# Attention with a gated output on eight cores: first tiles loaded in pieces, and x and the gate transposed as four-byte words on TensorE

## The diff under test

The first five tiles of x are loaded, and waited for, in four pieces each. VectorE normalises each tile in two halves. TensorE transposes x as f32 words of two bf16 neighbours, 16 pieces a tile instead of 32, and ScalarE's copy takes the two halves of the words apart; the host reorders the rows of the weights to match. The identity is loaded in f32 by SyncE and cast by VectorE. Before the turns of the first two tiles TensorE multiplies the identity by itself. The order of the turns and value blocks of the first tiles is new, and `value` waits for one quarter of the copies at a time. The gate is transposed by TensorE in two f32 pieces at the last step of its block, into an unused part of bank 7, and copied by ScalarE; the DMA transposition is gone. In the last head the gate's matmuls are spread one step shorter.

```diff
@@ plan
-                spread([f0 + b], list(range(base + (0, 10, 24, 38)[b], base + (10, 24, 38, 52)[b])))
+                spread([f0 + b], list(range(base + (0, 9, 23, 37)[b], base + (9, 23, 37, 51)[b])))
@@ buffers
-        ych = [b16(36352 + 1024 * i, 512) for i in range(4)]
+        yft = [b16(36352 + 1024 * i, 512) for i in range(3)]
+        yc = b16(39424, 512)
-        yfeat = b16(50688, 512)
+        yps = bank[7][:, 256:512]
+        id32, m32f = f32(51200, 128), f32(61952, 128)
@@ gpsimd
             def x_load(t):
-                e.dma_start(out=xs[t % 3], in_=xb[128 * t:128 * t + 128, :]).then_inc(s_x[t % 3], 16)
+                if t < NPT:
+                    for q in range(4):
+                        e.dma_start(out=xs[t % 3][:, 1024 * q:1024 * q + 1024],
+                                    in_=xb[128 * t:128 * t + 128, 1024 * q:1024 * q + 1024]).then_inc(s_xp[t][q], 16)
+                else:
+                    e.dma_start(out=xs[t % 3], in_=xb[128 * t:128 * t + 128, :]).then_inc(s_x[t % 3], 16)
             x_load(0)
-            e.dma_start(out=c_id[:], in_=i128).then_inc(s_id, 16)
-            e.dma_start(out=c_m32[:], in_=m32).then_inc(s_m32, 16)
             x_load(1)
@@ sync
+            e.dma_start(out=id32, in_=i128).then_inc(s_id, 16)
+            e.wait_ge(s_tr, 12)
+            e.dma_start(out=m32f, in_=m32).then_inc(s_m32, 16)
...
-                for g in GATE_Y.get(st, ()):
-                    e.wait_ge(s_y, g + 1)
...
-                    e.dma_start_transpose(out=ych[g % 4].rearrange("p (t c) -> p t c", c=128), in_=yfeat).then_inc(s_yt, 16)
@@ vector
+            e.wait_ge(s_id, 16)
+            e.tensor_copy(c_id[:], id32).then_inc(s_idc, 1)
             for t in range(NT):
...
                 for i in range(8):
+                    if t < NPT and i % 2 == 0:
+                        e.wait_ge(s_xp[t][i // 2], 16)
                     e.bn_stats(bst[:, 6 * i:6 * i + 6], x[:, 512 * i:512 * i + 512])
...
-                e.tensor_scalar(x, x, rsd, nmr, ALU.mult, ALU.add).then_inc(s_xn, 1)
+                e.tensor_scalar(x[:, :2048], x[:, :2048], rsd, nmr, ALU.mult, ALU.add).then_inc(s_xn, 1)
+                e.tensor_scalar(x[:, 2048:], x[:, 2048:], rsd, nmr, ALU.mult, ALU.add).then_inc(s_xn, 1)
@@ vector, gate_y
-                if g >= 1:
-                    e.wait_ge(s_yt, 16 * g)
-                e.scalar_tensor_tensor(out=yfeat, in0=tbuf, scalar=1.0, in1=ubuf,
+                if g >= 3:
+                    e.wait_ge(s_yt, g - 2)
+                half = lambda a: a.rearrange("p (two c) -> p two c", two=2)
+                e.scalar_tensor_tensor(out=yft[g % 3].rearrange("p (c two) -> p two c", two=2),
+                                       in0=half(tbuf), scalar=1.0, in1=half(ubuf),
                                        op0=ALU.add, op1=ALU.mult).then_inc(s_y, 1)
@@ scalar
-                    e.copy(xn4[:, tb, 8 * i:8 * i + 8, c0:c0 + 128],
-                           bank[i][:].bitcast(BF16).rearrange("p (fc c) -> p fc c", c=128)).then_inc(s_tev, 1)
+                    e.copy(xn4[:, tb, 8 * i:8 * i + 8, c0:c0 + 128].rearrange("p (g two) c -> p g two c", two=2),
+                           bank[i][:].bitcast(BF16).rearrange("p (g c two) -> p g two c", g=4, two=2)).then_inc(s_tev, 1)
...
+                if n % 16 == 15 and 0 <= n < 64 * NH:
+                    u = n // 16
+                    e.wait_ge(s_yt, u + 1)
+                    if u >= 1:
+                        e.wait_ge(s_avf, u)
+                    e.copy(yc.rearrange("p (two g c) -> p two g c", two=2, g=2),
+                           yps.bitcast(BF16).rearrange("p (g c two) -> p two g c", g=2, two=2)).then_inc(s_yc, 1)
@@ tensor, turn
-                e.wait_ge(s_xn, t + 1)
                 for i in range(4):
+                    if i % 2 == 0:
+                        e.wait_ge(s_xn, 2 * t + i // 2 + 1)
...
-                    for j in range(8):
-                        fc = 8 * i + j
-                        mm = e.transpose(pt[:, 128 * j:128 * j + 128], xs[t % 3][:, 128 * fc:128 * fc + 128], c_id[:])
+                    for j in range(4):
+                        g = 4 * i + j
+                        mm = e.transpose(bank[i][:, 128 * j:128 * j + 128],
+                                         xs[t % 3].bitcast(F32)[:, 128 * g:128 * g + 128], id32)
@@ tensor, value
-                e.wait_ge(s_tev, 4 * t + 4)
...
                 for fc in range(32):
+                    if fc % 8 == 0:
+                        e.wait_ge(s_tev, 4 * t + fc // 8 + 1)
@@ tensor, the first tiles
+            def idle_turns(n):
+                for _ in range(n):
+                    e.matmul(bank[7][:, 0:128], c_id[:], c_id[:], start=True, stop=True)
+            e.wait_ge(s_idc, 1)
+            e.wait_ge(s_xp[0][1], 16)
+            idle_turns(14)
+            e.wait_ge(s_xp[0][2], 16)
+            idle_turns(14)
+            e.wait_ge(s_xp[0][3], 16)
+            idle_turns(40)
             turn(0)
+            e.wait_ge(s_xp[1][1], 16)
+            idle_turns(24)
+            e.wait_ge(s_xp[1][3], 16)
+            idle_turns(36)
+            turn(1)
             value(0, 0, 1)
-            turn(1)
             value(1, 0, 1)
+            turn(2)
+            value(2, 0, 1)
             value(0, 1, 1)
...
@@ tensor, attention steps
+                    if n >= 16:
+                        e.wait_ge(s_yc, n // 16)
+                    norms = r + 1
                     e.matmul(bank[7][:, 0:16], c_m32[:], part[:, 16 * (r % 2):16 * (r % 2) + 16],
...
+                if n >= 0 and n % 16 == 15:
+                    u = n // 16
+                    e.wait_ge(s_y, GATE_OF[(u // 4, u % 4)] + 1)
+                    e.wait_ge(s_nmax, norms)
+                    if u >= 1:
+                        e.wait_ge(s_yc, u)
+                    for g in range(2):
+                        mm = e.transpose(yps[:, 128 * g:128 * g + 128],
+                                         yft[u % 3].bitcast(F32)[:, 128 * g:128 * g + 128], id32)
+                    mm.then_inc(s_yt, 1)
@@ host, _cols
-    return np.ascontiguousarray(m.reshape(32, 128, -1).transpose(1, 0, 2).reshape(128, -1))
+    return np.ascontiguousarray(m.reshape(16, 128, 2, -1).transpose(1, 0, 2, 3).reshape(128, -1))
```

More of the change, by code:

```diff
@@ L18 @@
 NT = 16
+NPT = 5
 RSC = 0.08838834764831843
@@ L196, in build_nc @@
         s_x = [sem("s_x0"), sem("s_x1"), sem("s_x2")]
+        s_xp = [[sem(f"s_xp{t}_{q}") for q in range(4)] for t in range(NPT)]
         s_wv = [sem(f"s_wv{i}") for i in range(4)]
@@ L200, in build_nc @@
         s_out = [sem("s_out0"), sem("s_out1")]
-        s_yt = sem("s_yt")
         s_tr, s_v, s_lg, s_fill, s_s, s_av = sem("s_tr"), sem("s_v"), sem("s_lg"), sem("s_fill"), sem("s_s"), sem("s_av")
-        s_prt = sem("s_prt")
+        s_prt, s_yt = sem("s_prt"), sem("s_yt")
         s_nrm, s_htr = sem("s_nrm"), sem("s_htr")
         s_fev = [sem("s_fev0"), sem("s_fev1")]
+        s_yc = sem("s_yc")
         s_sd, s_tev, s_exp, s_sq, s_t, s_hwT = sem("s_sd"), sem("s_tev"), sem("s_exp"), sem("s_sq"), sem("s_t"), sem("s_hwT")
-        s_ini, s_var, s_xn, s_vadd, s_lev, s_hw = sem("s_ini"), sem("s_var"), sem("s_xn"), sem("s_vadd"), sem("s_lev"), sem("s_hw")
+        s_ini, s_idc, s_mc, s_var, s_xn, s_vadd, s_lev, s_hw = sem("s_ini"), sem("s_idc"), sem("s_mc"), sem("s_var"), sem("s_xn"), sem("s_vadd"), sem("s_lev"), sem("s_hw")
         s_rope, s_nmax, s_bq, s_y, s_avf, s_res = sem("s_rope"), sem("s_nmax"), sem("s_bq"), sem("s_y"), sem("s_avf"), sem("s_res")
@@ L275, in _ @@
                 n = st - PRO
-                for g in GATE_Y.get(st, ()):
-                    e.wait_ge(s_y, g + 1)
-                    if g >= 1:
-                        e.wait_ge(s_yt, 16 * g)
-                    if g >= 4:
-                        e.wait_ge(s_avf, g - 3)
-                    e.dma_start_transpose(out=ych[g % 4].rearrange("p (t c) -> p t c", c=128), in_=yfeat).then_inc(s_yt, 16)
                 if n % 16 == 1 and 1 < n <= 64 * NH + 1:
@@ L305, in vadd @@
                                 bvrow.rearrange("p (k c) -> p k c", c=128), ALU.add).then_inc(s_vadd, 1)
+            e.wait_ge(s_id, 16)
+            e.tensor_copy(c_id[:], id32).then_inc(s_idc, 1)
             for t in range(NT):
                 x = xs[t % 3]
-                e.wait_ge(s_x[t % 3], 16 * (t // 3 + 1))
+                if t >= NPT:
+                    e.wait_ge(s_x[t % 3], 16 * (t // 3 - (NPT - 1 - t % 3) // 3))
                 for i in range(8):
+                    if t < NPT and i % 2 == 0:
+                        e.wait_ge(s_xp[t][i // 2], 16)
                     e.bn_stats(bst[:, 6 * i:6 * i + 6], x[:, 512 * i:512 * i + 512])
@@ L318, in _ @@
                 e.drain()
-                e.tensor_scalar(x, x, rsd, nmr, ALU.mult, ALU.add).then_inc(s_xn, 1)
+                e.tensor_scalar(x[:, :2048], x[:, :2048], rsd, nmr, ALU.mult, ALU.add).then_inc(s_xn, 1)
```

(45 more changed lines are left out.)

## The computation

```
x = L0_attn_x                                   # (4, 2048, 4096)
xn = _layernorm(x, axis=-1)
s = _L0_attn_ref(xn, wq, bq, wk, bk, wv, bv)    # q, k with rope; 32 heads, 8 kv heads, D = 128
    scores = einsum('bqhd,bkhd->bhqk', q, k) / sqrt(D)
    probs = softmax(scores)
    out = einsum('bhqk,bkhd->bqhd', probs, v)
g = _silu(_L0_ffn_ref(xn, W_base, b_base, W_router, b_router, lora_A, lora_B))
    base_out = xn @ W_base.T + b_base
    weights = sparsemax(xn @ W_router.T)        # 8 experts
    expert_out = einsum('bser,bse,ero->bso', h, weights, lora_B),  h = xn @ lora_A
x = x + s * g
```

## Baseline

| | before |
|---|---|
| time, median of 3 runs | 1851.94 us |
| lowest and highest of them | 1695.13 and 1957.29 us |
| profiled execution, its own time | 1694.6 us |
| its span, slowest core | 1692.7 us (all cores 1690.3 to 1692.7) |
| TensorE matmul busy | 1647.1 us, 97% |
| ScalarE busy | 892.6 us, 53% |
| VectorE busy | 689.8 us, 41% |
| DMA, mean | 63 GB/s |
| chain that ended last, TensorE's share | 92% |

### Profiler output for the unedited kernel

How to read it: one execution, slowest core, us unless ns; L and a number is a source line. 1 busy time by engine, 2 the same in 40 slices (tenths; PEclk the granted TensorE clock), 3 DMA queues, 4 the chain that set the end, 5 groups by cost and what they waited for, 6 DMA issues and landing times.

```text
span 1692.7 us, 35001 instructions; the slowest of 8 cores (1690.3 to 1692.7 us)
## 1 busy us (share of the span) xinstructions
PE 1647.1 (97%) x11808; PEld 924.9 (55%) x11808; DVE 689.8 (41%) x1836; ACT 892.6 (53%) x1333; POOL 87.1 (5%) x193
## 2 busy tenths in 40 slices
PE   2899999999999999999999999999999999999998
PEld 2755754555555555555555555555555555555555
DVE  4688265242443333333524242424424242424242
ACT  2344014554556565644556565544556565656566
POOL 1000000000000000000000000000000000000000
PEclk9999999999999999999999999999999999999999
DMA  9965612222222222222222323232232222232311
GB/s 149 159 107 94 110 25 38 61 55 51 48 58 58 58 58 58 58 51 52 56 58 48 69 47 65 52 80 46 49 61 55 61 55 61 55 61 55 61 33 45
DMA packets 62923, 106.62 MB, mean 63 GB/s; under 512 B 38688, under 2 KB 38688, under 8 KB 55456
## 3 DMA queue, kind: packets, MB, share of 16 engines
q0 software_dynamic: 8784, 62.13, 22.4%
q1 hardware_dynamic: 53968, 42.24, 9.1%
HBM read 141.32 MB, written 16.78 MB: 93 GB/s over the span
## 4 chain that ended last, share of the span: by engine, by line
PE 92%; DMA 4%; DVE 2%; issue 1%; DVEq 0%; POOL 0%; ACT 0%; ACTq 0%; POOLq 0%
PE pb L626 31%; PE pb L622 27%; PE pb L638 14%; PE pb L654 13%; PE pb L563 5%; DMA ar<-wvp 2%; PE pb L601 2%; DMA ar<-xb 2%; PE pb L554 1%; DVE ar L311 0%; DVE ar L422 0%; DVE part L425 0%; DVE ar L366 0%; DVE ar L399 0%; ACT ar L511 0%
## 5 line engine op out<-in xcount | busy, mean ns | idle before, releaser
L511 ACT ACTIVATE ar<-pb,cneg 128x512 bf16<-128x512 f32 x1024 | 701.4, 687 | 585.3 <-PE pb L654 578.7
L626 PE MATMUL pb<-xnt,ar 128*128 128x512 bf16 x2560 | 636.8, 379 | 0.0
L622 PE MATMUL pb<-xnt,ar 128*128 128x512 bf16 x2048 | 527.3, 379 | 0.0
L638 PEld LDWEIGHTS pb<-vt,ar 128*128 128x128 bf16 x4096 | 301.1, 98 | 202.3 <-issue 1.3
L654 PE MATMUL pb<-ar 128*128 128x512 bf16 x1024 | 388.0, 379 | 0.5 <-ACT ar L511 0.5
L626 PEld LDWEIGHTS pb<-xnt,ar 128*128 128x128 bf16 x2560 | 249.9, 98 | 248.4
L638 PE MATMUL pb<-vt,ar 128*128 128x129 bf16 x4096 | 378.5, 220 | 0.4 <-ACT ar L511 0.4
L622 PEld LDWEIGHTS pb<-xnt,ar 128*128 128x128 bf16 x2048 | 200.4, 98 | 191.7
L563 PE MATMUL pb<-ar,xnt 128*128 128x128 bf16 (+1 forms) x896 | 118.9, 295 | 12.8 <-DMA ar<-wvp 8.7
L422 DVE STREAM_TRANSPOSE ar<-ar 128x512 bf16<-128x512 bf16 x80 | 56.9, 711 | 156.7 <-ACT ar L533 156.2
L375 DVE RECIPROCAL rz<-pb 128x2 f32<-128x2 f32 x128 | 15.2, 160 | 255.8 <-PE pb L638 255.8
(11 more groups left out here) (68 smaller groups left out, 671.2 us busy)
## 6 DMA issues: line engine op xcount, KB each, us to landing
ar<-wblk POOLq DMA_DIRECT2D x36, 1056.0 KB, 10.6
ar<-xb POOLq DMA_DIRECT2D x16, 1024.0 KB, 11.0
ar<-xr SPq DMA_DIRECT2D x64, 256.0 KB, 2.7
out<-ar SPq DMA_DIRECT2D x64, 256.0 KB, 2.0
ar<-wvp POOLq DMA_DIRECT2D x4, 1024.0 KB, 29.7
ar<-law POOLq DMA_DIRECT2D x1, 1088.0 KB, 9.8
ar<-ar SPq DMA_TRANSPOSE x64, 2.7
ar<-cosf POOLq DMA_DIRECT2D x1, 512.0 KB, 15.9
```

The costliest lines, as they stand in the source:

```text
L511: e.activation(exps[n % 4], bank[n % 3][:], AF.Exp, bias=cneg[:, u % 8:u % 8 + 1], scale=RSC).then_inc(s_exp, 1)
L622: mm = e.matmul(ps[:], wt[:, 128 * j:128 * j + 128], xn4[:, b, j, :] if j < 32 else hwT[:, 512 * b:512 * b + 512], start=j == 0, stop=j == 32)
L626: mm = e.matmul(ps[:], wt[:, 128 * j:128 * j + 128], xn4[:, b, j, :], start=j == 0, stop=j == 31)
L638: mm = e.matmul(bank[3 + k // 2][:, 256 * (k % 2):256 * (k % 2) + 129], exps[m % 4][:, 128 * k:128 * k + 128], vt4[:, i, u // 16, 0:129], ...
```

## Forecast, written ahead of the run

TensorE was taken as the bound from about 82 us, loads before. Start -2, turns -4, gate +7, copies and waits +2 gave +3, or +14 at double price; leaning cheaper, about +6: 1701 us, range 1688 to 1738.

## On the chip

Run time went up by 1.4%.

| | after |
|---|---|
| time, median | 1720.89 us |
| ratio to the kernel before | 1.0142, 95% interval 1.0100 to 1.0184 |
| profiled execution, its own time | 1720.89 us |
| its span, slowest core | 1719.3 us (all cores 1712.9 to 1719.3) |
| TensorE matmul busy | 1671.5 us, 97% |

The change costs about 25 us. Some executions of either kernel had a lower TensorE clock on the cores of a die and took much longer; they are left out of all ratios, and the 1851.94 us of the first table is one of them.

A forecast was written before the change was run, and what follows sets the result against it.

The forecast's parts named there:

- the gate's work lands on a saturated engine: Attention stretch: 128 gate transpositions move from a DMA to busy TensorE, costing 7 us at 56 ns, 14 at double, 29 at four times.
- the head: Time up to the sixth tile's turn: its load still bounds it, so 0 to 3 us gained, -2 in the sum.
- the price of a four-byte transposition: Tile turns and gate: one, two or four times the two-byte 56 ns; no row showed it.
- the cheaper half: Four-byte pieces in turns and gate: the lean between unchanged price (+3 us) and double (+14 us), giving about +6 us.
- The 4 us: Tile turns behind the sixth tile: half as many pieces save 0.9 us on each of eleven tiles, capped near 4 by VectorE.
- the new waits: Waits added by the change, counted together with ScalarE's new copies: perhaps 0 to 5 us, 2 in the sum.
- The same bytes in the same sequence: Loads of x: order unchanged, only the first five tiles cut, so the sixth tile's load still lands behind everything queued ahead.
- earlier values: Tiles 0 to 3 before the sixth tile's turn: value blocks come earlier, mostly becoming a longer wait for the sixth tile.
- the unchanged price: Turns and gate: a four-byte transposition costs the same 56 ns as a two-byte one; turns save 4 us, gate costs 7.
- +3: Whole kernel, four-byte pieces at 56 ns: -2 start, -4 turns, +7 gate, +2 copies and waits, in us.

## Afterwards

### Why the prediction was right and wrong

**Main cause.** The forecast was 1701 us, 6 us above the kernel before; the change cost about 25. The gate's transposition, moved from a DMA to TensorE, costs nearly the whole loss: with the gate alone put back the kernel took 1697.29 us against 1720.89, 23.6 us less. TensorE was the engine that set the time of the attention steps, busy for all 1310 us of their stretch before the change, so everything given to it there adds to the end. Two parts were measured. The 128 transpositions themselves take 14.1 us (64 pairs of 0.22 us); with the waits removed, 15.1 us of loss remained over the kernel with the gate put back. The rest is twelve waits, 7.9 us of idleness, for the norm bound (a matmul and a maximum per block of queries or keys, from which the exponential's offset comes, in the same PSUM bank as the transposed gate); with the norm moved one step later they were gone and the kernel took 1712.43 us, 8.5 us less.

**Right: the gate's work lands on a saturated engine.** The prediction counted nothing back for the DMA's transposition and TensorE's at its full time, and the runs bear it out. It also held that neither pieces nor a warmed TensorE would shorten the head by much, since the sixth tile's load bounds it. The head was indeed not shortened, but the load is only one of two reasons (see the head below).

**Wrong: the price of a four-byte transposition.** This is the step that failed most: 11 us of the miss. The prediction offered one, two or four times the two-byte 56 ns, had no row for it and leaned to the cheaper half, which was a guess. The trace has 109 ns, twice. So the gate costs 14 us and not 7, and the turns gain nothing where 4 us were counted: a turn takes 1.75 us where it took 1.79. (The 4 us did not follow from VectorE's row either: busy 34.04 of 40 us, it left 15% of the stretch free, and half a turn less is 0.9 of a tile's 8.7 us, 10%.) With the gate in four two-byte pieces the kernel took 1721.19 us, the same. The Trainium skill, "TensorE: Matmul & The Clock Gate", Terms, has a transpose mode that is four times faster for FP32. No run here shows what a piece would cost without it; the four-byte piece took twice a two-byte one.

**Wrong: the new waits.** The prediction gave 0 to 5 us, 2 in the sum, to ScalarE's copies and the new waits together, and did not look at which steps they meet. From 200 us on TensorE waited for ScalarE twice, for 0.5 and 0.2 us, no longer than before the change. The waits for the norm are 7.9 us in the trace, and the kernel without them was 8.5 us faster; the schedule shows where they come from: a norm's matmul comes 8 steps behind its fill, its reduction one step later, and in every head whose 64 steps fill no key blocks, the last head apart, the third query block's fill ends at step 55, so its norm falls on step 63, the last step of a block of 16, where the gate is transposed. That is 12 of the 16 heads. The program makes the transposition wait there for VectorE, whose reduction reads the bank that the transposition writes; no run left that wait out.

**Wrong: the head.** The time up to the sixth tile's turn, counted as 2 us gained, lost about 2: with the gate put back the kernel took 1.0013 times the kernel before (1.0003 to 1.0024), and the sixth tile's turn started at 84.8 us in the mean of the cores, before at 82.0. Two things hold that tile. The first is its load. "The same bytes in the same sequence" was no ground for the same landing time: in pieces the saturated DMA engines moved 159 GB/s between 20 and 40 us where they had moved 167, on the same core, and with three of the five tiles whole 172; with VectorE's first bias addition moved out of its way (one time, 1696.78 us), the sixth tile's statistics began when the load had landed, 2.5 us later than before. The second is the new order. VectorE adds the bias to the first value tile before it takes the sixth tile's statistics; the last block of that value tile stood ahead of the fifth tile's turn and now stands behind it, and the addition starts at 71.9 to 77.6 us where it started at 69.9 to 72.2. On four of the eight cores of the changed kernel the statistics then followed without a wait for the load, so the "earlier values" of the prediction came later. That order was not put back by itself. The late constants can hold the sixth tile too: with two tiles in pieces the bias row landed at 86.9 us and the kernel took 1705.11 us; with the constants also first it took 1698.93 us and waited for the first value tile. Which of them weighs most is not settled.

Added up: at the unchanged price the prediction had +3. The price lacks 11 us (7 for the gate, 4 for the turns), the waits 6.5 (8.5 in place of 2) and the head 4 (2 lost in place of 2 gained): 24.5, and about 25 were measured.

### What to carry to other kernels

A transposition on an engine that is busy without a gap costs its full time, whatever it replaces; here the DMA that did it before cost the end nothing that the trace shows, since TensorE had no gap in the attention steps. When new work goes into a fixed schedule, write out the steps at which it meets the other users of its buffer: the twelve collisions could be counted before any run. When the order of the first pieces of work is changed, look for what another engine does in between: an addition that waits for a block now issued later can hold up a load that has already landed. Merging two narrow pieces into one wide piece pays only if the wide one is cheaper than two, and that is one row to measure first.

### What the runs showed of the hardware

A four-byte 128x128 transposition took 109 ns in sequence, a two-byte one 55 to 56 ns (0.22 us for two and for four in the attention steps). The weight loads of the two, in the trace of the changed kernel and of the one with two-byte pieces (ns min/median/max):

```profile
L727 PEld LDWEIGHTS pb<-ar x128: 137/141/144, 299.1 to 1712.6; 128*128 128x128 f32 x128
```

```profile
L724 PEld LDWEIGHTS pb<-c_id,ar x256: 95/98/98, 298.6 to 1712.0; 128*128 128x128 bf16 x128
```

The four-byte load takes 141 ns, the two-byte load 98. The Trainium skill, "TensorE: Matmul & The Clock Gate", Weight-path perf modes, says that the fast weight load needs an input that is not FP32; the longer load agrees, but no run separates it from the matmul's share of the 109 ns.

The warmed clock did not last. On the slowest core the first turn, 1.1 us after the identity's multiplications, took 1.94 us (this view counts the last piece to its end) at a granted clock of 1.00; the third, after 7.5 us in which TensorE waited, took 3.65 at a granted clock of 0.50, and so did the sixth tile's, after 2.8. From the timeline of the changed kernel:

```profile
16.53 1.94 PE L575 MATMUL pb<-ar 128*128 128x128 f32 x16 [1.10 <-DVE ar L327]
38.65 3.65 PE L575 MATMUL pb<-ar 128*128 128x128 f32 x16 [7.46 <-DVE ar L327]
```

A granted clock of 0.50 is the lower of the two clock levels (1.2 in place of 2.4 GHz). The sixth tile's turn ran at it in the kernel before too, in 3.57 us, so the multiplications in the head gave that turn nothing.
